# A recommendation tower on one core: last lookup batch in one piece, row numbers loaded first, PSUM pairs rotated, dot products by 64 samples

## The chip, the cores and the metric

One core of one Trainium2 chip runs the kernel. Times are device microseconds (us) of one execution. The kernel before takes 107.6 us, the median of 3 runs (107.35 to 108.38).

## The reference, cut to what matters

```python
e = jnp.stack([tbl_f[ids[:, f]] for f in range(27)], axis=1)   # 512 samples x 27 features x 128
dot = jnp.einsum('bnd,bmd->bnm', e, e)                         # all dot products of a sample's 27 rows
z = dot.reshape(512, 27 * 27)[:, idx]                          # the 351 pairs i < j
h = jnp.concatenate([z, dense_ctx], axis=1)                    # 351 + 16 columns
h = jnp.maximum(h @ W_top1 + b_top1, 0.0)                      # 367 -> 512
h = jnp.maximum(h @ W_top2 + b_top2, 0.0)                      # 512 -> 256
y = h @ W_top3                                                 # 256 -> 1
```

All arrays are float32. The tables have 1,000 to 125,000 rows of 128 numbers. (The first line is the reference's list of 27 lookups, written as a loop.)

## The kernel before, in words

The 512 samples make four tiles of 128. The kernel collects the embedding rows in `eT` (128 numbers on the partitions, then 512 samples by 32 slots, 27 of them features), computes a 27x27 block of dot products for each sample, and puts those through three layers, tile by tile.

The rows come in two ways. Fifteen features are **gathered**: POOL issues one indirect DMA for each of 15 slots and each tile (L272; the last four of tile 3 go over a joined table, L266), 60 in all, in order. They start once `idx`, the row numbers, has landed. TensorE turns each gathered block by a transpose (`turn_rows`, L607, in groups of 4, 4, 3 and 4 slots; `turn_joined`, L616, for 32 samples of tile 3 at a time), and ScalarE copies the result into `eT` (`store_rows`, L324; `store_joined`, L331).

Twelve features with 1,000 rows are **looked up by products**. They go in 7 batches of 1, 1, 2, 2, 2, 2 and 2 tables. A table's 1,000 rows are 8 chunks of 125. For a chunk, VectorE writes a one-hot tile (L450, by comparing the ids with the row number; one tile in eight is made by ScalarE in two steps, L293 and L305), and TensorE multiplies the chunk's numbers with it, once with their high part and once with the low rest (L575, L576; L440 makes the low part on VectorE, L285 the high part on ScalarE). A chunk needs its one-hot tile and its half of the table. After 8 chunks ScalarE copies the two PSUM banks of a batch into `eT` (`store_batch`, L311). The copies alternate between two PSUM pairs.

The last batch is cut in two halves of 256 samples (`lookup_last`, L594, L595; `store_last`, L317): the first half serves tiles 0 and 1, and while the second half runs, tile 0's dot products are put between its chunks.

**Dot products** (L637): one 32-column product for each sample. A tile's 128 go in four parts of 32 samples into one PSUM pair, `gram = pair[3]`. VectorE then packs a tile (`pack`: two transposes, L461 and L464, and a copy, L467). The next tile's dot products wait for the second of the three (`blocks_short`), as they write the same pair. Then TensorE turns `z` (`turn_z`, L649), VectorE copies it (`store_z`, L472, L474), and the layers follow (`layer1`, L664; `layer2`, L678; `output`, L685), with ScalarE's bias and relu between (L336, L341, L346).

TensorE's order is written out by hand (L730 to L817). Each engine runs its list in order, so an instruction that waits holds all that stand behind it. For tile 3 the order is: for each of four parts, turn 32 joined samples, let ScalarE copy them, one product that only keeps the engine busy (L723), then the part's dot products. After the last of them comes the tail: VectorE packs tile 3 in two pieces (L541 on), then the three layers, spread over TensorE, ScalarE and VectorE, and the output.

Loads are issued by SP in a list of its own (L211 on): the ids of batch 0, then `idx`, then tables and ids in turn. At the start TensorE runs 8 products of the identity with itself (L728).

```python
lookup_pair = [pair[0], pair[3]]
gram = pair[3]
h1_bank = [bank[3], bank[0]]
h2_bank = [bank[1], bank[3]]
y_bank = bank[1]
```

## Time and profile before

| | |
|---|---|
| median of 3 runs | 107.6 us (107.35 to 108.38) |
| the profiled execution | 106.88 us |
| its span in the trace, first to last instruction | 105.1 us |
| TensorE (PE) busy | 94.8 us, 90% |
| VectorE (DVE) busy | 57.3 us, 55% |
| ScalarE (ACT) busy | 55.7 us, 53% |
| GpSimd (POOL) busy | 65.1 us, 62% |
| granted TensorE clock, mean | 1.000 |

The profiled execution took 1.78 us more than its span, which lies before the first and behind the last recorded instruction. It is 0.72 us below the median of the runs. Times in the trace count from the span's start. PE is TensorE's products, PEld its weight loads, SP the engine that only issues loads. L575 is line 575 of the kernel before. In the chain of work that ended last, a piece's length is the time it adds to the chain; in the order of time, it is how long the instruction took, which for TensorE includes what overlaps with the next one.

### The profile page before, as it was taken

The numbers are of one execution on the slowest core, as the hardware profiler recorded it, in microseconds if no ns is written. First come the engines' busy times: TensorE is split into PE (matmuls) and PEld (weight loads), VectorE is DVE, ScalarE is ACT, GpSimd is POOL, SyncE is SP. The second block draws the span as 40 slices with busy tenths as digits, with TensorE's granted clock in tenths as the row PEclk, the third lists the DMA queues.
The fourth block names the chain that finished last, engine by engine and source line by source line (L and its number), as shares of the span: only waits on it lengthen the run. The fifth ranks groups of instructions, "written<-read, shape, count | busy, mean of one in ns | idle before, by whom it ended". The sixth has DMA issues, their size and how long they took to land.

```text
span 105.1 us, 3429 instructions
## 1 busy us (share of the span) xinstructions
PE 94.8 (90%) x1516; PEld 79.6 (76%) x1516; DVE 57.3 (55%) x103; ACT 55.7 (53%) x88; POOL 65.1 (62%) x67
## 2 busy tenths in 40 slices
PE   4879789999999999999999799999999699974892
PEld 4755658788888888889998588997897498753890
DVE  5576999999999998999600440062003500007121
ACT  5269999909919959529911622545232165321131
POOL 3277887787777877777877777777777770000000
PEclk9999999999999999999999999999999999999999
DMA  2899999576784998322022222212122121000000
GB/s 56 231 328 410 375 279 349 189 242 206 230 344 100 239 316 195 108 51 55 6 64 58 61 55 52 56 50 56 50 69 67 52 50 25 6 6 0 6 0 1
DMA packets 7123, 13.37 MB, mean 127 GB/s; under 512 B 2580, under 2 KB 3348, under 8 KB 7108
## 3 DMA queue, kind: packets, MB, share of 16 engines
q1 hardware_dynamic: 5044, 8.95, 26.1%
q0 software_dynamic: 1920, 3.94, 13.9%
q10 hardware_dynamic: 144, 0.26, 0.8%
q8 instruction: 12, 0.20, 0.7%
q14 instruction: 3, 0.02, 0.1%
HBM read 13.14 MB, written 0.00 MB: 125 GB/s over the span
## 4 chain that ended last, share of the span: by engine, by line
PE 79%; ACT 7%; DMA 4%; DVE 4%; issue 3%; SPq 1%; ACTq 0%
PE pair L575 16%; PE pair L576 16%; PE pair L637 12%; PE pair L664 8%; PE pair L607 6%; PE pair L678 5%; DMA table_raw<-packed 4%; PE pair L594 4%; PE pair L595 4%; PE pair L704 3%; ACT eT L324 2%; PE pair L716 2%; ACT onehot L305 1%; ACT distance L293 1%; PE pair L685 1%
## 5 line engine op out<-in xcount | busy, mean ns | idle before, releaser
L272 POOL DMA_INDIRECT rows<-table,idx x56 | 60.5, 1080 | 19.9 <-issue 16.5
L575 PE MATMUL pair<-onehot,table_hi 128*128 128x512 f32 x80 | 32.1, 401 | 2.3 <-DVE table_lo L440 1.7
L576 PE MATMUL pair<-onehot,table_lo 128*128 128x512 f32 x80 | 31.2, 390 | 0.0
L450 DVE TENSOR_SCALAR onehot<-ids_all,rowidf 128x1024 fp32r<-128x1024 int16 (+1 forms) x41 | 25.4, 672 | 1.8 <-DMA ids_all<-ids_onehot 1.2
L575 PEld LDWEIGHTS pair<-onehot,table_hi 128*128 128x128 f32 x80 | 15.0, 188 | 7.3 <-DVE onehot L450 1.9
L576 PEld LDWEIGHTS pair<-onehot,table_lo 128*128 128x128 f32 x80 | 15.0, 188 | 2.8
L324 ACT COPY eT<-pair 128x512 f32<-128x512 f32 (+1 forms) x15 | 8.7, 583 | 14.4 <-PE pair L607 14.2
L440 DVE TENSOR_TENSOR table_lo<-table_raw,table_hi 128x1024 fp32r<-128x1024 f32 (+1 forms) x14 | 14.9, 1062 | 1.6 <-ACT table_hi L285 1.6
L637 PEld LDWEIGHTS pair<-eT 128*32 128x32 f32 x1024 | 11.3, 110 | 5.1 <-ACT eT L324 1.4
L637 PE MATMUL pair<-eT 128*32 128x27 f32 x1024 | 13.6, 195 | 1.7 <-ACT eT L324 0.9
L285 ACT CAST table_hi<-table_raw 128x1024 fp32r<-128x1024 f32 (+1 forms) x14 | 12.7, 930 | 2.9 <-DMA table_raw<-packed 2.9
L461 DVE STREAM_TRANSPOSE blocks<-pair 128x416 f32<-128x416 f32 x3 | 1.9, 617 | 21.7 <-PE pair L637 16.5
L664 PE MATMUL pair<-zT,w_sb 128*128 128x128 f32 (+1 forms) x72 | 9.7, 281 | 0.5 <-DVE zT L472 0.5
L336 ACT ACTIVATE h<-pair,b_sb 128x128 f32<-128x128 f32 x12 | 4.4, 367 | 9.5 <-PE pair L664 9.4
L664 PEld LDWEIGHTS pair<-zT,w_sb 128*128 128x128 f32 (+1 forms) x72 | 8.6, 191 | 0.9 <-issue 0.7
L607 PE MATMUL pair<-ident,rows 128*128 128x128 f32 x56 | 8.6, 276 | 0.0
L311 ACT COPY eT<-pair 128x1024 f32<-128x1024 f32 (+1 forms) x6 | 8.4, 1394 | 0.1
L305 ACT ACTIVATE onehot<-distance,one 128x512 fp32r<-128x512 f32 (+1 forms) x9 | 8.2, 916 | 0.1
L594 PE MATMUL pair<-onehot,table_hi 128*128 128x256 f32 x32 | 8.3, 297 | 0.0
L595 PE MATMUL pair<-onehot,table_lo 128*128 128x256 f32 x32 | 7.8, 282 | 0.0
L607 PEld LDWEIGHTS pair<-ident,rows 128*128 128x128 f32 x56 | 6.5, 141 | 0.9 <-issue 0.2
L541 DVE STREAM_TRANSPOSE blocks<-pair 128x160 f32<-128x160 f32 (+1 forms) x2 | 0.8, 396 | 11.5 <-PE pair L637 11.5
(60 smaller groups left out, 91.5 us busy)
## 6 DMA issues: line engine op xcount, KB each, us to landing
table_raw<-packed SPq DMA_DIRECT2D x10, 512.0 KB, 3.9
ids_all<-ids_onehot SPq DMA_DIRECT2D x5, 256.0 KB, 4.6
w_sb<-w SPq DMA_DIRECT2D x2, 512.0 KB, 6.2
rows<-table,idx POOLq DMA_INDIRECT x56, 3.3
table_raw<-packed SPq DMA_DIRECT2D x3, 256.0 KB, 5.2
table_raw<-packed ACTq DMA_DIRECT2D x1, 256.0 KB, 3.3
ids_all<-ids_onehot SPq DMA_DIRECT2D x2, 128.0 KB, 3.9
w_sb<-w SPq DMA_DIRECT2D x1, 222.0 KB
```

Of the source, the lines that this page charges most:

```text
L272: pool.indirect_dma_start(out=rows[t % 2][:, s, :], out_offset=None, in_=tables[s][:, :], in_offset=bass.IndirectOffsetOnAxis(ap=idx[:, t, ...
L285: nc.scalar.copy(table_hi[u % UNITS][:, 0:BATCH_SIZES[n] * HALF_COLS], raw_half(n, half)).then_inc(hi_made, 1)
L324: nc.scalar.copy(eT[:, t * P:(t + 1) * P, s0:s0 + width], rows_bank[n % 2][:, 0:width * P].rearrange("p (s b) -> p b s", b=P)).then_inc(ro ...
L440: nc.vector.tensor_tensor(table_lo[u % UNITS][:, 0:width], raw_half(n, half), table_hi[u % UNITS][:, 0:width].bitcast(F32), ALU.subtract). ...
L450: nc.vector.tensor_scalar(ring_tile(i), ids_all[:, BATCH_START[n] * B:BATCH_START[n + 1] * B], rowidf[:, c:c + 1], None, ALU.is_equal).the ...
L575: nc.tensor.matmul(acc, table_hi[u % UNITS][:, k:k + D], hot, start=(c == 0), stop=False)
L576: last = nc.tensor.matmul(acc, table_lo[u % UNITS][:, k:k + D], hot, start=False, stop=(c == CHUNKS - 1))
L594: nc.tensor.matmul(acc, table_hi[u % UNITS][:, k:k + D], hot, start=(c == 0), stop=False)
L595: last = nc.tensor.matmul(acc, table_lo[u % UNITS][:, k:k + D], hot, start=False, stop=(c == CHUNKS - 1))
L607: last = nc.tensor.transpose(rows_bank[n % 2][:, s * P:(s + 1) * P], rows[t % 2][:, s0 + s, :], ident[:, :])
L637: last = nc.tensor.matmul(gram[32 * q:32 * q + 32, g // 16, g % 16 * F:(g % 16 + 1) * F], eT[:, b, :], eT[:, b, 0:F], start=True, stop=True)
L664: last = nc.tensor.matmul(h1_bank[n % 2][:, 0:P], w1_sb[0:k, c, n * P:(n + 1) * P], zT[0:k, c, :], start=(c == 0), stop=(c == 2))
```

## The change

The last batch of lookups is done like the others, 512 samples wide, in one piece. Tile 0's dot products stand behind it, where they were between its chunks. The PSUM pairs rotate: lookups use three pairs in turn, and the dot products alternate between `pair[3]` (tiles 0 and 2) and `pair[0]` (tiles 1 and 3), so they no longer wait for the last tile's `pack`; layer 2 and the output of a tile use its own dot-product pair, once `pack` has read it. Dot products stand in the order in two parts at a time, 64 samples, but for tile 3, whose first two parts stay apart. On SP `idx` goes first, and the ids of batches 0 and 1 are one load. ScalarE makes 7 one-hot tiles (it made 9) and casts batch 2's tables before it stores batch 0. The warm-up is 5 identity products and 27 small ones of the dot products' shape. `keep_warm_between` and the transpose at L788 are gone. In the last stage `turn_joined`, layer 2 and the dot products of tile 3 take turns.

```diff
-WARMUP = 8
+WARMUP = 5
+WARMUP_TILES = 27
...
-ACT_TILES = (6, 7, 14, 22, 30, 38, 46, 54, 62)
+ACT_TILES = (7, 14, 22, 30, 38, 46, 54)
...
-        lookup_pair = [pair[0], pair[3]]
-        gram = pair[3]
+        lookup_pair = [pair[0], pair[3], pair[1]]
+        gram = [pair[3], pair[0]]
...
-        h1_bank = [bank[3], bank[0]]
-        h2_bank = [bank[1], bank[3]]
-        y_bank = bank[1]
+        h1_bank = [bank[3], bank[2]]
+
+        h2_bank = [bank[6:8], bank[0:2]]
+        y_bank = [bank[6], bank[0]]
...
-            load_ids(0)
             sp.dma_start(idx[:, :, :], ids_gather).then_inc(idx_loaded, 16)
+            load_ids(0, 2)
             load_half(0, 1)
-            load_ids(1)
             load_half(1, 0)
             load_half(1, 1)
-            load_ids(2)
+            load_ids(2, 3)
...
-            make_distance(6)
-            make_onehot(6)
             make_distance(7)
             make_onehot(7)
             split_hi(1, 0)
             split_hi(1, 1)
             make_distance(14)
             make_onehot(14)
-            store_batch(0)
             split_hi(2, 0)
             split_hi(2, 1)
+            store_batch(0)
             store_batch(1)
...
-                    else:
-
-                        pe.wait_ge(blocks_short, t)
+                    elif t >= 2:
+
+                        pe.wait_ge(y_stored, t - 1)
...
-            for c in range(CHUNKS):
-                lookup_last(0, c)
+
+            lookup(LAST, 0, CHUNKS - 2)
             turn_rows(1, 0)
-
-
-            lookup_last(1, 0)
-            lookup_last(1, 1)
+            lookup(LAST, CHUNKS - 2, CHUNKS)
+            turn_rows(1, 1)
             dot_products(0, 0)
-            lookup_last(1, 2)
-            lookup_last(1, 3)
             dot_products(0, 1)
-            turn_rows(1, 1)
-            lookup_last(1, 4)
-            lookup_last(1, 5)
-            dot_products(0, 2)
-            lookup_last(1, 6)
-            lookup_last(1, 7)
-            dot_products(0, 3)
             turn_rows(1, 2)
             turn_rows(1, 3)
-
+            dot_products(0, 2)
+            dot_products(0, 3)
+
+            turn_z(0)
             dot_products(1, 0)
-            turn_rows(2, 0)
-            turn_z(0)
             dot_products(1, 1)
...
             turn_z(2)
-            nc.tensor.transpose(bank[5][:, 0:P], ident[:, :], ident[:, :])
-            layer1(2, 0)
-            layer1(2, 1)
             turn_rows(3, 1)
-            layer1(2, 2)
-            layer1(2, 3)
+            for n in range(C1):
+                layer1(2, n)
+
+            turn_rows(3, 2)
+            turn_joined(0)
             layer2(2, 0)
-            turn_rows(3, 2)
+            dot_products(3, 0)
+            turn_joined(1)
             layer2(2, 1)
-            turn_joined(0)
+            turn_joined(2)
+            dot_products(3, 1)
             output(2)
-            dot_products(3, 0)
-            for part in range(1, PARTS):
-                turn_joined(part)
-                keep_warm_between()
-                dot_products(3, part)
+            turn_joined(3)
+            dot_products(3, 2)
+            dot_products(3, 3)
```

TensorE, from the end of tile 0's dot products to the first transposes of `z`, before (`rows_gathered1_2` is tile 1's third group of slots, the `z` rows are `turn_z(0)`):

```order
L637 MATMUL pair<-eT 32x27 x32
L607 MATMUL pair<-ident,rows 128x128 [waits rows_stored,rows_gathered1_2]
L607 MATMUL pair<-ident,rows 128x128 x2
L607 MATMUL pair<-ident,rows 128x128 [waits rows_stored,rows_gathered1_3]
L607 MATMUL pair<-ident,rows 128x128 x3
L637 MATMUL pair<-eT 32x27 [waits blocks_short,rows_stored]
L637 MATMUL pair<-eT 32x27 x31
L607 MATMUL pair<-ident,rows 128x128 [waits rows_stored,rows_gathered0_0]
L607 MATMUL pair<-ident,rows 128x128 x3
L649 MATMUL pair<-ident,z 128x128 [waits batch_stored_act,dense_loaded,z_packed]
```

The same engine and place now, from the last lookup batch's store on (L586 are the dot products, L557 the transposes of rows, L596 those of `z`):

```order
L586 MATMUL pair<-eT 32x27 [waits batch_stored_act,padding_zeroed,rows_stored]
L586 MATMUL pair<-eT 32x27 x63
L557 MATMUL pair<-ident,rows 128x128 [waits rows_stored,rows_gathered1_2]
L557 MATMUL pair<-ident,rows 128x128 x2
L557 MATMUL pair<-ident,rows 128x128 [waits rows_stored,rows_gathered1_3]
L557 MATMUL pair<-ident,rows 128x128 x3
L586 MATMUL pair<-eT 32x27 x64
L596 MATMUL pair<-ident,z 128x128 [waits dense_loaded,z_packed]
L596 MATMUL pair<-ident,z 128x128
L596 MATMUL pair<-ident,z 111x128
L586 MATMUL pair<-eT 32x27 [waits rows_stored]
```

Between tile 0's last dot product and `turn_z(0)` there stood two groups of transposes, 32 dot products of tile 1 and another group; now nothing stands there.

TensorE, the last stage before the tail, before (L678 is layer 2, L616 `turn_joined`, L685 the output, L723 the product that keeps the engine busy):

```order
L678 MATMUL pair<-h,w_sb 128x128 x4
L616 MATMUL pair<-ident,rows 128x128 [waits rows_stored,joined_gathered0]
L685 MATMUL pair<-h,w_sb 1x128 [waits h2_stored] x2
L637 MATMUL pair<-eT 32x27 [waits rows_stored]
L637 MATMUL pair<-eT 32x27 x31
L616 MATMUL pair<-ident,rows 128x128 [waits rows_stored,joined_gathered1]
L723 MATMUL pair<-table_hi 128x512
```

And now (L621 is layer 2, L566 `turn_joined`, L628 the output):

```order
L566 MATMUL pair<-ident,rows 128x128 [waits rows_stored,joined_gathered0]
L621 MATMUL pair<-h,w_sb 128x128 [waits h1_stored,blocks_short]
L621 MATMUL pair<-h,w_sb 128x128 [waits h1_stored] x3
L586 MATMUL pair<-eT 32x27 [waits rows_stored]
L586 MATMUL pair<-eT 32x27 x31
L566 MATMUL pair<-ident,rows 128x128 [waits rows_stored,joined_gathered1]
L621 MATMUL pair<-h,w_sb 128x128 x4
L566 MATMUL pair<-ident,rows 128x128 [waits rows_stored,joined_gathered2]
```

Each `turn_joined` now has layer 2, dot products or the output between it and the dot products that need it, where before only the busy-keeping product stood there.

SP's first loads, before:

```order
L215 DMA ids_all<-ids_onehot 128x512
L223 DMA idx<-ids_gather 128x60
L219 DMA table_raw<-packed 128x512
L215 DMA ids_all<-ids_onehot 128x512
L219 DMA table_raw<-packed 128x512 x2
```

And now:

```order
L215 DMA idx<-ids_gather 128x60
L208 DMA ids_all<-ids_onehot 128x1024
L212 DMA table_raw<-packed 128x512 x3
L208 DMA ids_all<-ids_onehot 128x1024
L212 DMA table_raw<-packed 128x1024 x2
```

The first ids are now the second load and twice as large, and every table of batch 1 is one load earlier.

## Rows read from the trace of the kernel before

**Rows 1.** Engines by stretch: start and end, length, busy PE, PEld, DVE, ACT, POOL (instructions), PEclk.

```profile
15.40:46.40 31.00, 30.96 (x143) 25.41 (x144) 30.37 (x42) 22.09 (x23) 24.33 (x22) 1.00 0.71 220
95.10:105.10 10.00, 6.19 (x47) 5.19 (x47) 3.36 (x10) 1.89 (x6) 0.00 (x0) 1.00 0.01 2
```

**Rows 2.** Order of time, POOL: first and last gather (start, length, instruction).

```profile
4.50 1.34 POOL L272 DMA_INDIRECT rows<-table,idx  x1 [3.10 <-DMA idx<-ids_gather]
...
85.80 0.94 POOL L266 DMA_INDIRECT rows<-joined,idx_joined  x1 [0.30 <-issue]
```

**Rows 3.** DMA issues: KB each, median us from issue to landing.

```profile
rows<-joined,idx_joined POOLq DMA_INDIRECT x4, 2.5
```

**Rows 4.** The chain that ended last, from the joined rows to the tail.

```profile
90.37 0.27 PE pair L616
...
91.02 0.76 PE pair L637 x50
...
95.04 0.36 DVE blocks L541
```

**Rows 5.** Order of time, SP: the second load.

```profile
1.18 0.42 SPq L223 DMA_DIRECT2D idx<-ids_gather  x1
```

**Rows 6.** The loads of the ids, all seven.

```profile
DMA to landing us min/median/max: 3.1/4.6/7.5
```

**Rows 7.** Order of time, VectorE, the start.

```profile
3.98 1.28 DVE L450 TENSOR_SCALAR onehot<-ids_all,rowidf 128x512 fp32r<-128x512 int16 x3 [1.21 <-DMA ids_all<-ids_onehot]
5.18 0.68 DVE L440 TENSOR_TENSOR table_lo<-table_raw,table_hi 128x512 fp32r<-128x512 f32 x1
...
14.11 1.22 DVE L440 TENSOR_TENSOR table_lo<-table_raw,table_hi 128x1024 fp32r<-128x1024 f32 x1 [0.21 <-ACT table_hi L285]
15.26 2.07 DVE L450 TENSOR_SCALAR onehot<-ids_all,rowidf 128x1024 fp32r<-128x1024 int16 x3
```

**Rows 8.** The chain that ended last: first lookup of batch 2, batch 5's first and last.

```profile
15.44 0.47 PE pair L575
...
38.94 0.24 PE pair L575
...
46.00 0.23 PE pair L576
```

**Rows 9.** The chain that ended last, end of the last batch.

```profile
57.84 0.12 PE pair L595
57.96 0.89 PE pair L637 x52
...
59.36 1.15 ACT eT L324 x2
...
60.62 0.74 PE pair L637 x48
```

**Rows 10.** Order of time, ScalarE: two of the copies of a whole batch.

```profile
42.40 1.12 ACT L311 COPY eT<-pair 128x1024 f32<-128x1024 f32 x1
...
48.68 1.92 ACT L311 COPY eT<-pair 128x1024 f32<-128x1024 f32 x1
```

**Rows 11.** The chain that ended last, from tile 0's output to tile 2's layer 2.

```profile
70.81 0.53 PE pair L685 x4
...
80.41 0.63 DVE blocks L461
...
82.29 0.56 PE pair L649 x3
...
83.45 1.58 PE pair L664 x12
85.02 0.44 PE pair L607 x4
...
86.80 0.95 PE pair L678 x8
```

**Rows 12.** TensorE's identity products: duration ns min/median/max, first and last start.

```profile
L728 PE MATMUL pair<-ident x16: 275/421/582, 1.4 to 4.6; 128*128 128x128 f32 x16
```

More of the change, by code:

```diff
@@ L157, in dlrm_tower @@
         joined_idx_made = sem("joined_idx_made")
-        ids_loaded = [sem(f"ids_loaded{n}") for n in range(BATCHES)]
+        ids_loaded = [sem(f"ids_loaded{n}") for n in range(1, BATCHES)]
+        ids_loaded = [ids_loaded[0]] + ids_loaded
         raw_loaded = [[sem(f"raw_loaded{n}_{h}") for h in range(2)] for n in range(BATCHES)]
@@ L406, in _ @@
             store_y(1)
-            relu_h1(2, 0)
-            relu_h1(2, 1)
             store_rows(3, 1)
-            relu_h1(2, 2)
-            relu_h1(2, 3)
+            for c in range(C1):
+                relu_h1(2, c)
+            store_rows(3, 2)
+            store_joined(0)
             relu_h2(2, 0)
-            store_rows(3, 2)
+            store_joined(1)
             relu_h2(2, 1)
-            store_joined(0)
+            store_joined(2)
             store_y(2)
-            for part in range(1, PARTS):
-                store_joined(part)
+            store_joined(3)
             for c in (0, 2):
@@ L560, in _, with lookup @@
         def _(pe):
-            def lookup(n):
-                for c in range(CHUNKS):
+            def lookup(n, c0=0, c1=CHUNKS):
+                for c in range(c0, c1):
                     i = CHUNKS * n + c
```

165 lines of the change are left out of this document (57 added, 108 removed).

## The prediction

> **What bounds the kernel now.** I read the table of busy times first: TensorE is busy 90% of the span, every other engine under 65%. The engines by stretch say where: from 15.4 to 46.4 us, the lookups, TensorE works 30.96 of 31.00 us [rows 1], so nothing but fewer products can shorten that stretch. In the last 10.0 us, the tail, it works 6.19 us [rows 1]: there the three layers hand one tile from engine to engine, and the change leaves these steps as they are. Then I read POOL in the order of time. Its gathers follow one another from 4.50 us on, and the last starts at 85.80 [rows 2] and lands 2.5 us later [rows 3], at 88.3. The tail begins when VectorE starts to pack tile 3, at 95.04 [rows 4]. So POOL isn't the bound, but it is close behind. After the last gather come a turn, a copy and 32 dot products: 90.37 to 91.78 for one such part, 1.4 us [rows 4]. The tail could thus begin at 89.7 at the earliest, 5.3 us sooner than it does. What holds it back is TensorE's order between 46 and 95 us, and that is what the change rewrites. So I go through that order, with durations from rows, and compare with before at a few points.
>
> **The start.** `idx` was the second load, issued at 1.18 [rows 5]; it goes up by one issue, 0.42 us, and POOL with it. That is worth nothing by itself as long as POOL isn't the bound. The price is on the ids: their load is issued second, at 1.18, and is 256 KB, not 128. The seven loads of ids took 3.1 us at least and 4.6 in the median [rows 6], so they land between 4.3 and 5.8; before, VectorE began at 3.98 [rows 7]. I take 5.1, the middle. From there VectorE works without a gap to the first one-hot tile of batch 2, as its list now has: 14 narrow one-hots at 0.40 (three took 1.20 us, 3.98 to 5.18), 4 narrow splits at 0.68, a wide split 1.15 (14.11 to 15.26) and a wide one-hot 0.69 (2.07 for three) [rows 7]: 5.6 + 2.7 + 1.15 + 0.7 = 10.1 us. Batch 2 then starts at 15.2 instead of 15.44 [rows 8], with bounds 14.4 and 15.9. Before, VectorE waited for ScalarE's casts on this way, which now stand earlier in ScalarE's list. From batch 2 on TensorE is full, so the shift goes through: the last batch starts 0.3 us earlier, at 46.1 instead of 46.4 (bounds -1.0 and +0.5).
>
> The Trainium skill ("DMA: Bandwidth & Descriptors", Anatomy of one DMA) fits a DMA as 2.0 us plus its bytes over 436 GB/s. The ids would then take an estimated 2.6 us and land at 3.8, and the whole would come out some 1.3 us below my sum. The trace speaks against it: the smallest of these loads, 128 KB, took 3.1 us [rows 6] where the page makes 2.3.
>
> **The last batch and tile 0.** The lookups had 64 products of 256 samples at 0.12 us [rows 9], 7.7 us; now they are 32 of 512. Batch 5's 32 ran from 38.94 to 46.23, 7.3 us [rows 8]. With a group of four transposes (0.44 [rows 11]) they end at 53.8. Now come two waits that were not there. First, tile 0's dot products need ScalarE's copy of the batch, which before ran beside half a batch of lookups. It starts 0.2 us after the last product and takes 1.12 or 1.92 us [rows 10]. Batch 4, from `pair[0]`, took the short time, and batch 5, from `pair[3]`, the long one; the last batch now reads `pair[0]`, so I take 1.12. That is 55.2; a group of transposes fills 0.44 of it, TensorE waits 1.0 us. Then 64 dot products, 7 transposes (0.8 us), 64 more. A part of 32 took 0.74 us behind transposes and 0.89 behind lookups [rows 9], as entering and leaving the narrow products costs something; two parts together are bounded by 1.4 and 1.8, and I take 1.5. So tile 0 ends at 59.0. Second, `turn_z(0)` now stands right behind: all that is queued behind it waits for VectorE's `pack`. For tile 2 that took from 80.41 to 82.29, 1.9 us [rows 11], plus some 0.2 us to start: TensorE stands still until 61.1, and with `turn_z` (0.33) it begins tile 1's dot products at 61.4. Before it began them at 60.62, behind two copies that took 1.15 us [rows 9], and turned `z` later. On equal work that is 0.45 us lost, in spite of the earlier start: the two new waits eat what the lookups give.
>
> **Tiles 1 and 2.** From 61.4 to the end of `turn_z(2)` there follow: dot products in four pairs at 1.5 us, 6.0; layer 1 eight times at 0.79 (83.45: 12 records are two of them [rows 11]), 6.3; layer 2 four times at 0.95, 3.8; four groups of four transposes and one of three, 2.1; two outputs, 0.53 [rows 11] and, with a wait for relu, 0.8; two `turn_z`, 0.7. Sum 20.2, and 0.4 for the copy that tile 2's dot products wait for: 82.0. Before, `turn_z(2)` started at 82.29 and ended at 82.6, because `pack` of tile 2 came last there; now 3 us of layer work stand between, so that wait is gone. `store_z` then takes until 83.45 [rows 11], 0.8 us; before, TensorE stood still in it, now a group of transposes fills 0.44. Layer 1 of tile 2 starts at 82.8 instead of 83.45: 0.65 us gained. What is late next is this copy. As a test, the same list with single parts and the waits of before, for 60.62 to 83.45, comes out 0.3 us short of these 22.8 us.
>
> **Tile 3.** Layer 1 ends 3.2 us later, at 86.0. Then in order: three transposes, a joined turn, layer 2, a part, a turn, layer 2, a turn, a part, the output, a turn, two parts. 0.33 + 4 x 0.11 + 2 x 0.95 + 4 x 0.76 + 0.55 = 6.3, and 0.3 for a relu that layer 2 waits for: 92.6. Before, this was 95.04 [rows 4]: each of three parts went through turn, ScalarE's copy and dot products one after the other, 1.4 us or more each, and only the busy-keeping product lay beside it. Now layer 2 and the output lie between a turn and its part, so each copy (0.3 us) is covered; if a cover is gone, it costs 0.65 us a part (90.37 to 91.02 [rows 4]). The gathers are there in time: the last lands at 87.9, and its turn is due at 91. The tail's steps are the same, 10.06 us.
>
> **Sum.** The tail begins 2.4 us earlier: 0.3 at the start, minus 0.75 to tile 1, plus 1.1 in tiles 1 and 2, plus 1.8 in tile 3. The profiled execution goes from a span of 105.1 to 102.7 us, and from 106.88 to 104.5. The median of the runs lies 0.7 above the profiled one, so I give 107.6 - 2.4 = 105.2 us.
>
> **The rivals.**
> The clock falls: this is the one that ends slower. TensorE's identity products at the start took 275 to 582 ns each, 421 in the median, and the last began at 4.6 us [rows 12]: the engine begins at 1.2 GHz and comes to 2.4 only towards the end of 3.1 us of work, though the clock column shows 1.00 throughout. Between 54 and 61 us it now stands still for 1.0 and 2.1 us, with only dot products and transposes between, and the products that kept it busy in tile 3 are gone. Against it: in the tail before, it works only 6.19 of 10.0 us [rows 1], and the clock column stays at 1.00. At 1.2 GHz each us of work costs one more. If the clock comes back after 3.1 us, as at the start, 1.55 us of work took twice as long: 105.2 + 1.5 = 106.7. If it stays low over 4 us of work, the price is 4.0: 109.2. The point from which it decides is 2.4 us of work at the low level. The Trainium skill ("TensorE: Matmul & The Clock Gate", Part 1) calls the slow level the default, which activity lifts. It speaks against a change that takes work out of the gaps; by it alone one would expect 106.7 or more, and no row here shows a fall.
>
> The gains cancel: dot products cost 1.8 us a pair, as behind lookups (six pairs, 6 x 0.3 = 1.8 more), and the ids land late (0.7 more). For it speaks that a part took 0.89 as well as 0.74 [rows 9]; against it, that the higher one was paid at a change of kind, of which there are half as many. 105.2 + 1.8 = 107.0, with late ids 107.7.
>
> The change gives more: ids at 4.3 us, pairs at 1.4: 105.2 - 0.7 - 0.6 = 103.9. This lies within the forecast's own range.
>
> **How the numbers follow.** Forecast, 105.2 (own range 103.9 to 106.3): 0.60. Short fall of the clock, 106.7: 0.12. Gains cancel, 107.0 to 107.7: 0.15. Long fall, 109.2: 0.13. A measurement here can tell about 1%, 1.08 us: faster is below 106.5. The short fall lies on that border, so half of it counts as faster: 0.60 + 0.06 + 0.02 of the cancelled gains = 0.68. Same: 0.06 + 0.13 = 0.19. Slower: 0.13. The range from 103.8 to 107.8, a tenth wider below than the case that gives more, leaves out the long fall and little else.
>
> **What would show it.** In the profile of the changed kernel: POOL's first gather near 4.1 us; the first one-hot near 5.1 and batch 2 near 15.2; a wait of TensorE near 54 us of some 1.0 us that ends with ScalarE's copy, and one near 59 of some 2 us that ends with VectorE's copy into `z`; layer 1 of tile 2 near 82.8; no wait for a joined copy; VectorE's last pack near 92.6, and 10.1 us from there to the end. I am wrong if the first wait is nearer 1.8 us, if products behind the two waits take twice their time, if batch 2 starts after 15.9, or if the last pack starts after 94.

## The result: slower, and the profile after

The changed kernel takes 109.41 us (109.34 to 109.64, 4 runs), the kernel before, on the same chip, 107.99 (107.35 to 108.49): a ratio of 1.014, 95% interval 1.007 to 1.021. The forecast was 105.2. The profiled execution has a span of 107.8 us where 102.7 was forecast: 5.1 us are missing. Its clock averages 0.984. Executions of one kernel differ in the granted clock (before, it was at 1.00 in some and at 0.984 in others, which are about 1 us longer; after, at 0.984 in all four), so the ratios here compare the executions near the fastest of each kernel, while a time in us is the median of all.

The engines by stretch, after, cut at the points of the forecast (columns as in [rows 1]):

```profile
16.07:46.81 30.74, 30.74 (x144) 25.40 (x143) 29.71 (x39) 22.42 (x23) 23.73 (x24) 1.00 0.71 216
46.81:63.62 16.81, 13.06 (x309) 10.71 (x307) 6.36 (x9) 7.96 (x9) 12.85 (x14) 1.00 0.22 53
63.62:86.57 22.95, 21.24 (x630) 18.64 (x629) 5.23 (x12) 7.87 (x20) 15.94 (x17) 1.00 0.22 55
86.57:95.89 9.32, 9.04 (x307) 8.12 (x307) 0.14 (x1) 4.42 (x13) 0.00 (x0) 1.00 0.01 4
95.89:107.80 11.91, 7.88 (x47) 6.57 (x47) 3.42 (x10) 1.89 (x6) 0.00 (x0) 0.86 0.01 2
```

The second row begins with the last batch, the third with tile 1's dot products, the fourth with layer 1 of tile 2, the last with the last pack. Read against the forecast's points:

| stretch | forecast | measured | miss |
|---|---|---|---|
| to the last batch | 46.1 | 46.81 | +0.7 |
| last batch and tile 0 | 15.3 | 16.81 | +1.5 |
| tiles 1 and 2 | 21.4 | 22.95 | +1.55 |
| tile 3 to the last pack | 9.8 | 9.32 | -0.5 |
| tail | 10.06 | 11.91 | +1.85 |

TensorE in the order of time, after: start, length, instruction, and in brackets the idle time before it and what ended it.

```profile
7.18 0.77 PE L544 MATMUL pair<-onehot,table_hi 128*128 128x512 f32 x1 [2.33 <-DVE table_lo L418]
7.74 0.63 PE L545 MATMUL pair<-onehot,table_lo 128*128 128x512 f32 x1
...
56.03 1.78 PE L586 MATMUL pair<-eT 128*32 128x27 f32 x128 [0.76 <-ACT eT L299]
57.74 0.98 PE L557 MATMUL pair<-ident,rows 128*128 128x128 f32 x7
58.66 0.75 PE L586 MATMUL pair<-eT 128*32 128x27 f32 x55
60.16 0.82 PE L586 MATMUL pair<-eT 128*32 128x27 f32 x73 [0.75 <-issue]
63.14 0.55 PE L596 MATMUL pair<-ident,z 128*128 128x128 f32 x3 [2.16 <-DVE z L441]
63.62 1.70 PE L586 MATMUL pair<-eT 128*32 128x27 f32 x128
65.39 0.83 PE L608 MATMUL pair<-zT,w_sb 128*128 128x128 f32 x6
...
75.40 1.67 PE L586 MATMUL pair<-eT 128*32 128x27 f32 x108
78.02 0.38 PE L586 MATMUL pair<-eT 128*32 128x27 f32 x20 [0.94 <-issue]
78.33 2.33 PE L608 MATMUL pair<-zT,w_sb 128*128 128x128 f32 x18
...
100.06 3.26 PE L646 MATMUL pair<-zT,w_sb 128*128 128x128 f32 x16 [0.17 <-DVE zT L519]
```

Both waits of the forecast are there: 0.76 us for the copy (forecast 1.0), 2.16 for `pack` (about 2). New are two breaks in the middle of a row of dot products, 0.75 and 0.94 us, that no engine ends: "issue" means that the profile shows nothing that TensorE waited for. The last row is the clock: the same 16 products took 2.05 us in the kernel before, 3.26 here, at a granted clock of 0.50 until 102.6.

What the breaks have in common is seen on a DMA queue, q8 (packets, MB, and the packets' time as a share of 16 DMA engines' time). First the whole execution, then the stretch from 57.4 to 58.8 us:

```profile
q8 instruction: 12, 0.20, 0.8%
```

```profile
q8 instruction: 1, 0.02, 5.4%
```

Twelve packets of 16 KB, while TensorE ran 1528 products and as many weight loads, 3056 instructions: about 255 for a packet. That suggests that q8 brings TensorE its instructions, a block of 256 at a time; where the breaks stand shows it (below, in the part on why). The packet of the second row took 5.4% of 16 engines in 1.4 us, 1.2 us; it starts at 57.6, and TensorE goes on at 60.16. The packet at 75.7 belongs in the same way to the break that ends at 78.02. A pair of parts is 64 samples; each of these products counts as two in the trace, so a pair is 128 products with their loads, 256 instructions: a whole block in 1.7 us.

VectorE's first one-hot tile and the pack that opens the tail, after (to compare with [rows 7] and [rows 4]):

```profile
5.08 1.35 DVE L427 TENSOR_SCALAR onehot<-ids_all,rowidf 128x512 fp32r<-128x512 int16 x3 [2.31 <-DMA ids_all<-ids_onehot]
...
95.89 0.35 DVE L510 STREAM_TRANSPOSE blocks<-pair 128x160 f32<-128x160 f32 x1 [9.18 <-PE pair L586]
```

### The profile page after: what moved, and what is told of

Same layout as the page of the kernel before. It is cut to its first block, busy times and chain, and to the rows that moved or that the text cites. A ratio compares the mean times of both kernels' runs of the same rounds, so it can differ in the third digit from the quotient of the medians.

```text
span 107.8 us, 3433 instructions
## 1 busy us (share of the span) xinstructions
PE 94.3 (87%) x1528; PEld 79.7 (74%) x1528; DVE 57.4 (53%) x97; ACT 53.9 (50%) x83; POOL 63.0 (58%) x67
## 4 chain that ended last, share of the span: by engine, by line
PE 83%; DVE 5%; issue 4%; DMA 4%; ACT 3%; SPq 0%; DVEq 0%
PE pair L544 21%; PE pair L545 21%; PE pair L586 12%; PE pair L608 8%; PE pair L557 5%; PE pair L621 5%; PE pair L646 4%; DMA ids_all<-ids_onehot 4%; PE pair L658 1%; PE pair L596 1%; DVE onehot L427 1%; PE pair L628 1%; ACT eT L299 1%; PE pair L566 1%; ACT eT L306 1%
## 5 line engine op out<-in xcount | busy, mean ns | idle before, releaser
L264 POOL DMA_INDIRECT rows<-table,idx x56 | 58.4, 1042 | 19.7 <-issue 16.8
L544 PE MATMUL pair<-onehot,table_hi 128*128 128x512 f32 x96 | 39.0, 406 | 2.3 <-DVE table_lo L418 2.3
L545 PE MATMUL pair<-onehot,table_lo 128*128 128x512 f32 x96 | 38.3, 399 | 0.0
L427 DVE TENSOR_SCALAR onehot<-ids_all,rowidf 128x1024 fp32r<-128x1024 int16 (+1 forms) x49 | 31.4, 689 | 3.6 <-DMA ids_all<-ids_onehot 2.3
L544 PEld LDWEIGHTS pair<-onehot,table_hi 128*128 128x128 f32 x96 | 18.6, 194 | 6.3 <-DVE onehot L427 2.4
L545 PEld LDWEIGHTS pair<-onehot,table_lo 128*128 128x128 f32 x96 | 18.6, 194 | 3.8
L586 PE MATMUL pair<-eT 128*32 128x27 f32 x1024 | 13.3, 195 | 3.2 <-issue 1.9
L586 PEld LDWEIGHTS pair<-eT 128*32 128x32 f32 x1024 | 11.2, 109 | 5.7 <-issue 4.5
L557 PE MATMUL pair<-ident,rows 128*128 128x128 f32 x56 | 8.6, 276 | 0.0
L293 ACT ACTIVATE onehot<-distance,one 128x1024 fp32r<-128x1024 f32 (+1 forms) x7 | 7.2, 1033 | 2.1 <-PE pair L545 1.9
L557 PEld LDWEIGHTS pair<-ident,rows 128*128 128x128 f32 x56 | 6.6, 141 | 1.1 <-issue 0.2
L284 ACT ACTIVATE distance<-ids_all,rowidf 128x1024 f32<-128x1024 int16 (+1 forms) x7 | 7.2, 1026 | 0.0
L621 PE MATMUL pair<-h,w_sb 128*128 128x128 f32 x48 | 6.0, 275 | 0.0
L621 PEld LDWEIGHTS pair<-h,w_sb 128*128 128x128 f32 x48 | 5.7, 193 | 0.0
```

The costliest lines, as they stand in the source:

```text
L264: pool.indirect_dma_start(out=rows[t % 2][:, s, :], out_offset=None, in_=tables[s][:, :], in_offset=bass.IndirectOffsetOnAxis(ap=idx[:, t, ...
L427: nc.vector.tensor_scalar(ring_tile(i), ids_all[:, BATCH_START[n] * B:BATCH_START[n + 1] * B], rowidf[:, c:c + 1], None, ALU.is_equal).the ...
L544: nc.tensor.matmul(acc, table_hi[u % UNITS][:, k:k + D], hot, start=(c == 0), stop=False)
L545: last = nc.tensor.matmul(acc, table_lo[u % UNITS][:, k:k + D], hot, start=False, stop=(c == CHUNKS - 1))
L557: last = nc.tensor.transpose(rows_bank[n % 2][:, s * P:(s + 1) * P], rows[t % 2][:, s0 + s, :], ident[:, :])
L586: last = nc.tensor.matmul(gram[t % 2][32 * q:32 * q + 32, g // 16, g % 16 * F:(g % 16 + 1) * F], eT[:, b, :], eT[:, b, 0:F], start=True, s ...
```

## The experiments

Three causes were in question: blocks of instructions that come late, waits of the one-piece batch, and the clock. "Break" below means a break of TensorE that ends with "issue" after 45 us. The kernel before has one of 0.24 us, the changed kernel four, 2.2 us together.

**1. The start.** `e1` brings back the old warm-up, `e5` the old order of the first loads.

```diff
-WARMUP = 5            # e1
-WARMUP_TILES = 27
+WARMUP = 8
+WARMUP_TILES = 0
...
+            load_ids(0, 1)                    # e5
             sp.dma_start(idx[:, :, :], ids_gather).then_inc(idx_loaded, 16)
-            load_ids(0, 2)
             load_half(0, 1)
+            load_ids(1, 2)
```

> The changed kernel with the old warm-up (8 identity products, none of the small ones). Clock theory of the start: in the changed kernel the first 8 lookups took 0.43 us each, at 1.2 GHz, until 10.5 us; with the old warm-up the clock rises near 4.5 us as before, the first lookups take 0.23 us, and batch 2 starts at 15.2 to 15.6 us instead of 16.1: 0.5 to 0.9 us less. Rival (the late ids alone hold the start): lookups at 0.23 us, but batch 2 still at 16.1. Second rival: the wait for the ids until 7.2 us keeps the clock low whatever the warm-up, and nothing changes. TensorE's instruction stream is 96 instructions shorter here, so by the theory of instruction fetch the pauses of 0.75 and 0.94 us inside the dot products move or go as well.

> The changed kernel, with SyncE's first loads as before: ids of batch 0 alone and first, then the row numbers, ids of batch 1 fourth. Theory: the late ids keep TensorE idle until 7.2 us and that keeps its clock low. Then here the first one-hot starts near 4.0, the first lookup near 6.0, its products take 0.23 us and not 0.43, batch 2 starts near 15.3 (16.07 in the changed kernel), and the time is some 0.7 us below the changed kernel's: ratio to the kernel before near 1.007. Rival: the warm-up of 5 large and 27 narrow products is at fault by itself; then the first lookups stay at 0.43 although the ids are early, and batch 2 starts no sooner than 15.8.

`e1`: 110.79 us, ratio 1.022 (1.010 to 1.035). The first lookup starts at 7.00 and still takes 0.77, the next ones 0.63; the warm-up by itself is not the cause. Its breaks stand elsewhere than in the changed kernel: 2.02 us ends at 59.51, 1.19 at 86.96 in a run of layer 2, none near 78. Fewer products ahead of them, and the breaks move: they belong to a place in the stream of instructions, not to a group of products. `e5`: 109.58 us, ratio 1.006 (0.9996 to 1.012). Its first lookups:

```profile
5.98 0.77 PE L544 MATMUL pair<-onehot,table_hi 128*128 128x512 f32 x1 [1.14 <-DVE table_lo L418]
6.55 0.63 PE L545 MATMUL pair<-onehot,table_lo 128*128 128x512 f32 x1
```

Early ids, and 0.63 all the same, where a product at the high clock takes 0.39: the late ids don't explain the clock (its column shows 1.00 at the start; the low level is read from the durations alone). Batch 2 starts at 15.62 (16.07 in the changed kernel), between the two expectations, the last batch at 46.37 instead of 46.81. The late ids cost about 0.4 us, which is no more than the spread: in the changed kernel, `e2`, `e3`, `e6` and `e9`, alike up to there, batch 2 starts at 15.72 to 16.36; with early ids, in `e5` and `e10`, at 15.62 and 15.43.

**2. Clock, waits, place of the blocks.** `e2` adds four wide products that no one reads during the last pack; `e3` moves `turn_z(0)` behind tile 1's first dot products; `e4` adds 32 small products behind batch 1.

```diff
+            for _ in range(4):                # e2, behind dot_products(3, 3)
+                nc.tensor.matmul(zT_bank, table_hi[0][:, 0:P], table_hi[0][:, 0:B], start=True, stop=True)
...
-            turn_z(0)                         # e3
             dot_products(1, 0)
             dot_products(1, 1)
+            turn_z(0)
+            turn_rows(2, 0)
             layer1(0, 0)
-            turn_rows(2, 0)
```

> The changed kernel with four 512-wide products behind the last dot products, while VectorE packs tile 3. Clock theory of the tail: the clock fell to 1.2 GHz from 99.2 to 102.6 us because TensorE idled in the tail; with these products it stays at 2.4 and the tail, 11.9 us from VectorE's last pack to the end, goes back to 10.1: 1.8 us less, 107.6 us. Rival: the clock falls because of what the engine did earlier (tile 3's dot products without the busy-keeping products), and the tail stays at 11.9 or loses 0.1 more.

> The changed kernel with the first transposes of z moved behind the first 64 dot products of tile 1, so that VectorE's pack is covered. Wait theory: the 2.2 us in which TensorE stands still before these transposes go, 1.5 to 2 us less in all. Rival (instruction fetch): 128 dot products now follow each other, 512 instructions, two fetches of 16 KB; they run out of instructions, and pauses of some 1 us each take back most of the wait: 0.2 to 1 us less.

> The changed kernel with 32 more small products (128 instructions, whose results nobody reads) behind the lookups of batch 1, which shifts everything behind them by half a fetch of 256 instructions. Fetch theory: the pauses of 0.75 us at 59.4 and 0.94 us at 77 shrink to under 0.4 us in sum or move elsewhere, and the kernel gains 0.5 to 1.2 us less the 0.4 to 0.7 us of the products. Rival (the pauses belong to long runs of dot products as such, by a queue or PSUM): they stay where they are, and the kernel is 0.4 to 0.7 us slower.

`e2`: 111.51 us, ratio 1.033 (1.019 to 1.046). TensorE in the tail:

```profile
97.94 0.96 PE L733 MATMUL pair<-table_hi 128*128 128x512 f32 x3
100.20 0.39 PE L733 MATMUL pair<-table_hi 128*128 128x512 f32 x1 [1.30 <-issue]
...
102.71 2.05 PE L646 MATMUL pair<-zT,w_sb 128*128 128x128 f32 x16 [0.27 <-DVE zT L519]
```

The clock stayed high here (2.05), but a break of 1.30 us fell among the four products, and the clock fell at 62 to 68 us instead. `e3`: 110.01 us, ratio 1.016 (1.005 to 1.027). The wait for `pack` is gone; breaks of 1.05 and 1.84 us at 60.67 and 64.40 took its place. `e4`: 114.16 us, ratio 1.050 (1.036 to 1.064). The breaks moved to 61.52 (1.53) and 65.45 (1.14), none is left at 78; batch 2 starts 2.0 us later, 0.9 of it for the 32 products themselves.

**3. Parts of the change alone.** `e6` is the changed kernel with tiles 0 to 2 in parts of 32 again. `e7` is the kernel before with tiles 1 and 2 in pairs. `e8` is the kernel before with the changed order from tile 2's layer 1 on, on TensorE and ScalarE, and nothing else.

```diff
             dot_products(0, 0)                # e6, tile 0; tiles 1 and 2 alike
-            dot_products(0, 1)
             turn_rows(1, 2)
+            dot_products(0, 1)
             turn_rows(1, 3)
...
-            dot_products(1, 0)                # e7, tile 1; tile 2 alike
             turn_rows(2, 0)
             turn_z(0)
+            dot_products(1, 0)
             dot_products(1, 1)
...
-            layer1(2, 0)                      # e8; keep_warm_between is left out
-            layer1(2, 1)
             turn_rows(3, 1)
-            layer1(2, 2)
-            layer1(2, 3)
+            for n in range(C1):
+                layer1(2, n)
+            turn_rows(3, 2)
+            turn_joined(0)
             layer2(2, 0)
-            turn_rows(3, 2)
+            dot_products(3, 0)
...
```

> The changed kernel, with the dot products of tiles 0, 1 and 2 in parts of 32 again, other work of TensorE between them; nothing else is moved. Theory: TensorE's instructions come in blocks of 16 KB, each ready 2.2 to 2.9 us after its fetch begins, and 64 dot products in a row use a block up sooner; single parts do not. Then no pause that ends with 'issue' is left before 85 us, a part takes 0.75 to 0.9 us, twelve of them 9 to 10.5 us (12.3 in the changed kernel), the last pack starts near 93.5 (95.89), and the ratio is near 0.99. Rival: the dot products themselves became slower by the rotation of the PSUM pairs, or the layers wait for something else; then the last pack stays within 0.7 us of 95.9 and the ratio near 1.014.

> The kernel before, with one part of the change alone: the dot products of tiles 1 and 2 by 64 samples, four runs of 64, PSUM and all else as before. Theory (blocks of instructions): two to four pauses that end with 'issue', of 0.2 to 2.0 us each, within or right behind these runs, ratio 1.01 to 1.03. Rival (the rotation of the PSUM pairs makes the dot products slow): no such pause, runs of 64 at 1.5 to 1.7 us, ratio within 0.7% of 1.00.

> The kernel before, with the changed kernel's order from tile 2's layer 1 on alone (layer 2 and the output of tile 2 between the joined turns and the dot products of tile 3, the three busy-keeping products left out). Theory: this part of the change is worth 2.3 us (9.3 in place of 11.6); the last pack starts near 92.8 in place of 95.04, the tail stays at 10.1 us, ratio near 0.98. Rival: without the busy-keeping products the clock falls in the tail as in the changed kernel, 11 to 12 us from the last pack to the end: ratio 0.99 to 1.00. Second rival: a block of instructions is late among the dot products of tile 3 and takes 0.3 to 1 us of it.

`e6`: 109.30 us (4 runs, 107.60 to 110.42). The theory missed: breaks of 1.34 and 0.24 us are left, the clock falls at 65 to 68 us, the last pack starts at 96.41, 0.5 us later than in the changed kernel, and the span of 106.5 is shorter only by a tail in which the clock holds. Single parts took 0.74 to 1.07 us, so two are no cheaper than a pair. `e7`: 108.64 us, ratio 1.014 (1.006 to 1.022), but only one break of 0.41 in tiles 1 and 2, and a profiled span of 105.3, like before; how many breaks there would be was wrong. Its pairs took 1.8 to 2.05 us with PSUM as before, so the rotation of the PSUM pairs is not what makes them longer than 1.5. `e8`: 104.52 us, ratio 0.975 (0.966 to 0.983), faster than both kernels and without any break. By stretch, from 0.5 us ahead of layer 1 of tile 2 and from the last pack:

```profile
83.20:92.72 9.52, 9.42 (x312) 8.31 (x309) 0.56 (x2) 4.48 (x13) 2.93 (x4) 1.00 0.11 31
92.72:102.80 10.08, 6.20 (x47) 5.20 (x47) 3.42 (x10) 1.89 (x6) 0.00 (x0) 1.00 0.01 2
```

The last pack moves from 95.04 to 92.72, the tail stays at 10.08, and the clock holds without the busy-keeping products. Its first lookups take 0.63 us as in `e5`; batch 2 starts 0.3 us later than in the kernel before.

**4. All remedies on the changed kernel, and the one piece alone.** `e9` fills the two waits and the last pack with wide products (3, 8 and 4); `e10` joins `e5`, `e6`, a fill of 3, 5 and 4, and tile 2's first turn in the wait for `pack`. `e11` puts the one-piece batch on `e8`. `e12` moves one group of turns in `e8`.

```diff
-            for c in range(CHUNKS):           # e11; ScalarE's and VectorE's lists follow
-                lookup_last(0, c)
+            lookup(LAST, 0, CHUNKS - 2)
             turn_rows(1, 0)
-            lookup_last(1, 0)
-            lookup_last(1, 1)
+            lookup(LAST, CHUNKS - 2, CHUNKS)
+            turn_rows(1, 1)
             dot_products(0, 0)
-            lookup_last(1, 2)
-            lookup_last(1, 3)
+            turn_rows(1, 2)
             dot_products(0, 1)
-            turn_rows(1, 1)
-            lookup_last(1, 4)
-            lookup_last(1, 5)
+            turn_rows(1, 3)
             dot_products(0, 2)
-            lookup_last(1, 6)
-            lookup_last(1, 7)
             dot_products(0, 3)
-            turn_rows(1, 2)
-            turn_rows(1, 3)
...
-            dot_products(1, 0)                # e12
             turn_rows(2, 0)
+            dot_products(1, 0)
```

> The changed kernel, with 512-column products that no one reads in the waits that it opened: 3 in the wait for the last batch's copy, 8 in the wait for pack before turn_z(0), 4 during the last pack. Theory: standstills of TensorE let the clock fall in this kernel, at 59 to 69 us or in the tail, and each fall of 3.4 us costs 1 to 2 us; with the standstills filled the clock stays at 1.00 in the profile and in most runs, and the time is 0.5 to 1.5 us below the changed kernel's, ratio to the kernel before 1.000 to 1.010. The pauses that end with 'issue' stay. Rival: the falls follow from something else in the order (the long runs of narrow dot products); then the clock column is below 1.00 at 59 to 70 us here too, and the ratio is 1.014 or above.

> The changed kernel with every suspected cost taken away together: ids of batch 0 first as before, dot products of tiles 0 to 2 in parts of 32, tile 2's first turn in the wait for pack, 512-column products in what is left of the waits (3, 5 and 4). Theory (waits, blocks of instructions and the clock are the whole loss): pauses with 'issue' of under 0.6 us each, no fall of the clock, layer 1 of tile 2 near 83.5, last pack near 93, ratio 0.98 to 0.99. Rival: the one-piece last batch costs by itself, by the two waits that nothing useful fills; then layer 1 of tile 2 comes no earlier than 84.5 and the ratio is 1.00 or above.

> The kernel before with the changed order of tile 3 (0.975 of the time before, an earlier run), and on top of it the last batch in one piece with tile 0's dot products behind it in parts of 32; start, PSUM and tiles 1 and 2 as before. Theory: the one piece saves some 0.5 us of lookups and opens a wait of 0.8 us for its copy, and tile 0's dot products no longer lie beside the pack of anything, so it gives nothing or costs up to 1 us: tile 1's first dot products start at 60.5 to 61.8 (60.85 without it), ratio 0.975 to 0.985. Rival: the one piece is what brings the fall of the clock between 58 and 70 us; then the clock column falls there, and the ratio is 0.985 to 1.00.

> The kernel before with the changed order of tile 3, and tile 2's first turn moved ahead of tile 1's first dot products, where TensorE stood still for 0.85 us. If that wait is a cover for it, tile 1's second part starts 0.4 us earlier and the last pack at 92.3 in place of 92.72, ratio near 0.971. Rival: the wait is ScalarE's copy of tile 1's last rows, and what follows is bound by VectorE's pack and ScalarE; then the time is that of the run without this move, 0.975. In either case it shows again whether the order of tile 3 alone beats both kernels.

`e9`: 112.29 us (4 runs, 110.78 to 114.91). One execution kept a clock of 1.00 and its span was still 109.0, where the kernel before at that clock had 104.8 and 104.9: much is lost without any fall of the clock, though the 15 added products are work too. In the profiled one the clock fell at 98.8 us in spite of the fill, 0.5 us behind its last product and 1.9 us behind a break of 1.54 us. The tail, at a granted clock of 0.50:

```profile
98.90:105.70 6.80, 6.47 (x28) 6.14 (x29) 1.32 (x5) 1.11 (x4) 0.00 (x0) 0.50 0.01 2
```

`e10`: 110.92 us, ratio 1.023 (1.005 to 1.042), with six breaks, 5.6 us together, the most of all. The theory that waits and pairs were the loss falls here. `e11`: 110.77 us (4 runs, 108.61 to 111.55); even the fastest is 4 us over `e8`, and the wait for the copy is only 0.76 us. TensorE from tile 0's dot products to tile 1's:

```profile
55.20 0.74 PE L602 MATMUL pair<-eT 128*32 128x27 f32 x64 [0.76 <-ACT eT L309]
56.36 0.57 PE L602 MATMUL pair<-eT 128*32 128x27 f32 x43
58.69 0.38 PE L602 MATMUL pair<-eT 128*32 128x27 f32 x21 [1.76 <-issue]
59.59 1.36 PE L602 MATMUL pair<-eT 128*32 128x27 f32 x103
62.52 0.40 PE L602 MATMUL pair<-eT 128*32 128x27 f32 x25 [1.57 <-issue]
64.40 1.07 PE L602 MATMUL pair<-eT 128*32 128x27 f32 x64 [1.49 <-DVE blocks L453]
```

Two breaks, 3.3 us, of the 3.55 by which tile 1 starts later than in `e8` (60.85). `e12`: 104.53 us, ratio 0.980 (0.969 to 0.990): no gain over `e8`, as its rival said, but not for the rival's reason. Counted from the end of the lookups, tile 1's second part starts 0.45 us sooner, and two breaks that `e8` doesn't have, 0.43 and 0.15 us at 75.36 and 79.29, are more than that. The order of tile 3 beats both kernels again.

**5. Is it the pace?** `e13` is `e11` with four wide products behind each of tile 0's first three parts; `e16` has two small ones in the place of each four, as many instructions (a product of this type counts as two) without the time. `e14` is `e8` with tile 0's dot products behind all lookups, in two halves as before. `e15` is `e8` with the 32 products of `e4`. `e17` is `e11` once more.

```diff
             dot_products(0, 0)                # e13, three times
+            for _ in range(4):
+                nc.tensor.matmul(zT_bank, table_hi[0][:, 0:P], table_hi[0][:, 0:B], start=True, stop=True)
             turn_rows(1, 2)
```

> The kernel of the run with the one-piece batch on top of the changed tile 3 (pauses of 1.76 and 1.57 us that end with 'issue' within tile 0's dot products; tile 1's first dot products at 64.40), with 4 products of 512 columns that no one reads behind each of tile 0's first three parts, 12 in all at 0.23 us, 2.8 us of work. Theory: the dot products wait for TensorE's next block of instructions, which comes 2.2 to 2.9 us after its fetch begins, so work put in ahead is largely free: the two pauses shrink to 1.9 us or less together, tile 1's first dot products start at 64.2 to 65.5. Rival: the dot products are slow by themselves (PSUM, loads of weights), so the work comes on top: pauses as before, tile 1 at 66.7 to 67.3.

> The paced run again (one-piece batch on top of the changed tile 3), with each group of 4 wide products replaced by 2 small ones of the size of a dot product: as many instructions for TensorE, and 0.1 us of work in all where the wide ones were 2.8 us. Theory: it is the pace that counts, so the pauses with 'issue' come back, 2 to 4 us together among tile 0's dot products, and tile 1's first dot products start at 64.0 to 65.5 (64.40 without the pieces, 64.78 with the wide ones). Rival: the wide products removed the pauses only by moving where the blocks of instructions end; then no pause over 0.6 us here either, and tile 1 starts at 61.5 to 62.5.

> The kernel with the one piece on top of the changed tile 3 once more, beside the run with small pieces. If the pauses belong to the place of the blocks in the program, they come at the same dot products as in the first run (21 and 25 records left of their part) with the same length within 0.5 us, tile 1's first dot products at 64.4. Rival: they come by chance from run to run; then they stand elsewhere or differ by over 0.5 us.

> The kernel before with the changed order of tile 3, the last batch still in two halves of 256 columns, but tile 0's dot products and turns behind all of the lookups and no longer between them. Theory: what costs is that tile 0's dot products run without slow work between them, so their instructions are used up faster than blocks of them come: pauses with 'issue' of 1 to 3 us together at 56 to 63 us, ratio to the kernel before 0.99 to 1.01. Rival: the one piece itself (its copy, its 512-column products) is what costs; then no such pause, ratio 0.975 to 0.985.

> The kernel before with the changed order of tile 3, and 32 more small products of the size of a dot product behind batch 1, as in the earlier run that shifted the changed kernel. Theory: where dot products lie between slower work, it hardly matters where a block of instructions ends: pauses with 'issue' stay below 1.0 us together (none without the shift), and from the end of the lookups to the last pack it takes 34.8 us as before, within 0.9; the start of batch 2 is 0 to 2 us later by the products themselves. Rival: the kernel only had luck with where its blocks end; then pauses of 1.5 us and more come up, as the changed kernel has them.

TensorE in `e13`, the same stretch:

```profile
55.45 0.74 PE L602 MATMUL pair<-eT 128*32 128x27 f32 x64 [0.76 <-ACT eT L309]
56.12 1.19 PE L706 MATMUL pair<-table_hi 128*128 128x512 f32 x4
57.58 0.94 PE L602 MATMUL pair<-eT 128*32 128x27 f32 x64
58.45 1.20 PE L710 MATMUL pair<-table_hi 128*128 128x512 f32 x4
60.01 0.98 PE L602 MATMUL pair<-eT 128*32 128x27 f32 x64
60.92 1.19 PE L714 MATMUL pair<-table_hi 128*128 128x512 f32 x4
62.04 0.99 PE L602 MATMUL pair<-eT 128*32 128x27 f32 x64
64.78 1.03 PE L602 MATMUL pair<-eT 128*32 128x27 f32 x64 [1.75 <-DVE blocks L453]
```

Twelve more products, 2.8 us of work, and tile 1 starts 0.38 us later: both breaks are gone, and the work ran in their time. At 109.82 us (ratio 1.026, 1.014 to 1.039) it lies within the runs of `e11` and `e17` (108.61 to 112.26). `e16`: 112.59 us, ratio 1.032 (1.017 to 1.048):

```profile
59.57 0.40 PE L602 MATMUL pair<-eT 128*32 128x27 f32 x25 [1.70 <-issue]
...
63.40 0.74 PE L602 MATMUL pair<-eT 128*32 128x27 f32 x37 [1.42 <-issue]
```

The same count of instructions without the time, and the breaks are back; tile 1 starts at 65.60, behind lookups that ended 0.95 us later than in `e11`. The packets must be looked at before this is called the pace. In `e16` they start at 57.04 and 60.76, in `e11` at 56.1 and 59.9, but in `e13` at 49.9 and 58.8, though the three programs are the same up to 55 us. So the first break went because its block had come long before, for a reason that I can't show. The second is a fair comparison, as both programs have issued as many instructions there. In `e16` the packet starts at 60.76; TensorE, with 68 products to go before that block, is through with them at 61.98 and stands still until 63.40. In `e13` the packet starts at 58.76, and TensorE, with seven wide products and four transposes among the 100 before the same block, comes to it only at 62.26, 3.5 us after the packet: no break. `e17` (110.81 us, 2 runs) breaks at the same 21 and 25 records as `e11`, for 1.93 and 1.92 us: in one program the place repeats, the length varies. `e14`: 106.76 us, ratio 0.984 (0.976 to 0.992), with a break of only 0.58 us at 59.09 and tile 1 at 61.77, so both expectations hold in part: without cover tile 0 loses about 1 us, not 3.5. Here too, as in `e13`, the packet of the first of the two blocks starts early, at 47.96 and not at 56.1, so the first break of `e11` is missing; the 1.76 us of that break hang on a packet whose lateness the runs don't explain. `e15`: 108.33 us, ratio 1.005 (0.998 to 1.013):

```profile
64.41 0.22 PE L636 MATMUL pair<-eT 128*32 128x27 f32 x2 [1.12 <-issue]
94.55 0.61 PE L636 MATMUL pair<-eT 128*32 128x27 f32 x48 [1.39 <-issue]
```

Here the rival holds: 2.5 us of breaks in a kernel that had none. So the order of the kernel before escapes them in part by where its blocks happen to end, and not by its cover alone.

## Why the prediction was wrong

The sign was wrong. The forecast summed work and waits between engines, and had no term for the supply of TensorE's own instructions. Two of the signs that it named for being wrong came: batch 2 starts after 15.9, the last pack after 94.

**The start** was 0.7 us late. The ids landed as forecast, 5.08 for 5.1: 3.9 us from issue, so the estimate from the Trainium skill ("DMA: Bandwidth & Descriptors", Anatomy of one DMA), 2.6 us, was too low here. That section of the Trainium skill gives the fit for DMAs that GpSimd issues; this load is issued by SP. Batch 2 then started at 16.07, not 15.2; `e5` gives some 0.4 us of it to the ids, within the spread of the start, and the rest was not taken apart.

**Tile 0, and tiles 1 and 2.** This is the step that failed: "the two parts together are bounded by 1.4 and 1.8, and I take 1.5". Without their breaks, the six pairs took 1.71, 1.57, 1.77, 1.75, 1.99 and 1.68 us, 10.5 in place of 9.0. That is the rival in which the gains cancel, and nearly its price of 1.8; two parts of 32 are no cheaper, so fewer changes of kind saved nothing. On top come the breaks, for which the forecast had no term: 0.75 and 0.94 us in two of the six pairs. Together 3.2 us, about the miss of these two rows (3.05). The two waits were right in place and within 0.25 us in size.

What the breaks are: over the kernel before, the changed one and the 17 experiments, each profiled once, there are 61 of 0.1 us and more, from none in `e8` to six in `e10`. Each of the 61 ends between 2.19 and 2.90 us after a packet of q8 starts. And they have one place in common: counting TensorE's instructions from the start of the trace (products, weight loads, and its waits for semaphores), each of the 61 ends when 193 or 194 more than a multiple of 256 have been started, whichever kernel it is. So a break stands where a block of 256 ends and the next one is not there yet.

How long a block must last follows from the same traces. Taking packets and blocks in order, none of 206 blocks was begun sooner than 2.19 us after its packet started. From the third packet on, half of the packets start 0.8 to 1.3 us after TensorE enters the block before, and a tenth more than 1.9 us after, up to 4.7. Of the blocks from there on, the 29 that TensorE used up in under 3.06 us all ended in a break; the 111 without a break took 3.06 us or more, and between 3.06 and 4 us 22 of 50 had one. Wide lookups and layers last that long; dot products, 11 ns each (64 in 0.74 us), don't: in the pairs of the changed kernel and in tile 0 of `e11` and `e16`, 40 to 73 products were left when the packet started. The second break of `e13` and `e16` shows that this race counts and not the kind of product; `e1`, `e4` and `e15` show that instructions far ahead move the breaks to other products. Why some packets start late (the second one of `e1`, `e11`, `e16` and `e17` 4.7 to 4.8 us after TensorE entered the block before) stays open. The Trainium skill ("Runtime: NRT & Kernel Launch", Instruction fetch mechanics) speaks of blocks of 16 KiB, 256 instructions, and of the cost of crossing one as "mostly hidden". The size agrees with the trace; the cost was hidden in `e8` and 5.6 us in `e10`.

**Tile 3** was right: 9.3 us for 9.8, no wait for a joined copy, and `e8` shows this part alone to be worth 2.5% of the time, without the rest.

**The tail** was forecast "the same, 10.06"; it took 11.91: 0.29 us of it is a break (it ends at 98.47), and the clock fell to its low level between 99.2 and 102.6 us. The rival with a falling clock named another place, 54 to 61 us, and its 109.2 near the measured 109.4 is a coincidence of sums: the clock took some 1.6 of the 5.1 us here. That it isn't the main cause is shown by the changed kernel itself: from batch 2 to its last pack the granted clock is at 1.00, and at the last pack 3.3 of the 5.1 us are lost already, 0.7 of them at the start. What makes it fall was not settled: it fell in all 13 profiles with the one-piece batch, somewhere between 59 and 71 us or behind 98 us, and also in those of `e14` and `e15`, which have the two halves; the fill kept it high in the tail of `e2` and not in that of `e9`; and it held in `e8`, which has no busy-keeping products at all. The four profiles in which it held (the kernel before, `e7`, `e8`, `e12`) have breaks of 0.66 us at most, but `e13`, with 0.45, fell too. The rule of the Trainium skill on the clock ("TensorE: Matmul & The Clock Gate", Part 1), that activity lifts it, agrees with `e2`; the row of `e9` shows the low level with TensorE busy 6.47 of 6.80 us. That breaks help it to fall was only argued.

The best version found is `e8`, the kernel before with the changed order of tile 3: 104.5 us.

## What to carry to other kernels

Add up instructions as well as microseconds: a run of short products on TensorE can use up a block of instructions before the next one is there, so keep slow products between them (here a block of 256 had to last some 3 to 4 us), and look at where the packets of the instruction queue stand before trusting a forecast of a per cent or two. When breaks end with "issue" and nothing else, compare their ends with the starts of those packets. Try the parts of a change one by one: here one part gave 2.5%, and the others took it back and more.

## What the runs showed of the hardware

32 small products near the start, with the order behind them unchanged, took the breaks from none in `e8` to 2.5 us in `e15`, although its last lookup starts no later (57.7 us, in `e8` 57.9). Two executions of the same program (`e11`, `e17`) broke at the same products, for 1.57 and 1.92 us. And the high clock comes at the start in some executions near 4.4 us and in others near 10, with the same warm-up (the kernel before at 4.4, `e8` at 10), as the durations of the products tell; batch 2 then starts at 15.44 and 15.71.
